# Wider rows for x, weights turned by scaled matmuls, and values placed earlier in a wavelet and window-attention kernel

**Profiler page.** The page is one execution under the profiler, slowest core; times in us unless marked ns, Lnnn a source line. Parts: engine busy times, 40 slices in busy tenths (PEclk is TensorE's granted clock), DMA queues, the critical chain, the costliest instruction groups (busy, mean ns, idle before and its releaser), DMA issues.

```text
span 504.1 us, 26236 instructions
## 1 busy us (share of the span) xinstructions
PE 428.5 (85%) x11955; PEld 250.2 (50%) x11955; DVE 399.9 (79%) x648; ACT 344.6 (68%) x497; POOL 123.6 (25%) x200
## 2 busy tenths in 40 slices
PE   0007799999989998999999998999899999998971
PEld 0006355555555466555555545646555665555540
DVE  3899786996889698879899779969886986434983
ACT  0632578867877869677876788686877788757531
POOL 7102000010362009300641036200920065006300
PEclk9999898999989999999999999999999999999996
DMA  7651160173386867688578858785867257834855
GB/s 184 135 125 45 43 170 7 35 173 96 74 144 156 206 156 119 144 195 212 86 136 196 220 100 138 176 197 144 132 139 182 66 81 153 194 92 68 158 117 166
DMA packets 30830, 67.58 MB, mean 134 GB/s; under 512 B 10112, under 2 KB 13536, under 8 KB 30496
## 3 DMA queue, kind: packets, MB, share of 16 engines
q1 hardware_dynamic: 22976, 45.66, 37.9%
q0 software_dynamic: 7168, 19.02, 21.2%
q10 hardware_dynamic: 576, 1.24, 0.8%
HBM read 31.76 MB, written 16.78 MB: 96 GB/s over the span
## 4 chain that ended last, share of the span: by engine, by line
PE 58%; SPq 8%; DVE 7%; ACT 7%; issue 5%; DMA 3%; DVEq 0%; ACTq 0%
PE scores L1177 25%; PE bank L1177 10%; SPq L357 8%; PE scores L1208 6%; PE group L1231 4%; DMA stack<-staged 3%; PE group L1237 3%; PE group L1249 3%; PE group L1284 3%; PE scores L1200 2%; ACT probs L644 2%; ACT quer L682 1%; PE bank L1134 1%; DVE values L1040 1%; PE group L1325 1%
## 5 line engine op out<-in xcount | busy, mean ns | idle before, releaser
L1177 PE MATMUL scores<-stack,w_conv 64*32 64x512 f16 x4608 | 137.8, 387 | 7.9 <-DMA stack<-staged 4.3
L393 POOL DMA_DIRECT2D x_all<-in_x x112 | 88.8, 2902 | 218.5 <-DVE x_all L989 218.5
L1177 PEld LDWEIGHTS scores<-stack,w_conv 64*32 64x32 f16 x4608 | 68.1, 93 | 82.0 <-issue 26.2
L644 ACT ACTIVATE probs<-scores,t_unit 128x1024 f32<-128x1024 f32 x64 | 71.1, 1112 | 43.9 <-PE scores L1208 43.7
L1177 PE MATMUL bank<-stack,w_conv 64*32 64x512 f16 (+1 forms) x2736 | 70.2, 346 | 4.9 <-issue 4.9
L1208 PE MATMUL scores<-quer,q_unit 32*64 32x256 f32 x1024 | 69.0, 388 | 0.2 <-issue 0.2
L1177 PEld LDWEIGHTS bank<-stack,w_conv 64*32 64x32 f16 x2736 | 58.6, 92 | 20.7 <-issue 14.6
L1051 DVE RECIPROCAL inv_sum<-group 128x256 f32<-128x256 f32 x32 | 55.8, 1744 | 14.9 <-PE group L1237 14.1
L1231 PE MATMUL group<-probs,values 128*32 128x64 f32 x2048 | 43.3, 225 | 7.9 <-DVE values L1040 5.1
L1208 PEld LDWEIGHTS scores<-quer,q_unit 32*64 32x64 f32 x1024 | 34.1, 132 | 30.0 <-issue 21.3
L1231 PEld LDWEIGHTS group<-probs,values 128*32 128x32 f32 x2048 | 32.6, 111 | 32.2 <-issue 19.1
(11 more groups left out here) (139 smaller groups left out, 616.5 us busy)
## 6 DMA issues: line engine op xcount, KB each, us to landing
x_all<-in_x SPq DMA_DIRECT2D x128, 128.0 KB, 3.3
x_all<-in_x POOLq DMA_DIRECT2D x112, 128.0 KB, 6.5
out<-x_all SPq DMA_DIRECT2D x112, 128.0 KB, 2.8
stack<-staged SPq DMA_DIRECT2D x72, 132.0 KB, 3.3
stack<-staged POOLq DMA_DIRECT2D x24, 132.0 KB
stack<-staged SPq DMA_DIRECT2D x24, 99.0 KB, 3.3
out<-x_all SPq DMA_DIRECT2D x4, 256.0 KB, 4.7
stack<-staged SPq DMA_DIRECT2D x24, 33.0 KB, 3.3
```

The costliest lines, as they stand in the source:

```text
L393: pool.dma_start(residual[C * q:C * q + C, at:at + RUN], x_rows[bass.ds(C * img.i, C), of:of + RUN], accum_op=ALU.add).then_inc(added, 16)
L644: nc.scalar.activation(probs[:, u % 2], scores[u % 2][:, :, :, :], ACT.Exp, scale=t_unit[:, :]).then_inc(exped, 1)
L1177: last = nc.tensor.matmul(bank[BANK_OF[name]][C * t:C * t + C, at:at + HW * rows], w_conv[2 * C * half:2 * C * half + 2 * C, split, pair, ...
```

**Starting point.**

| what | value |
|---|---|
| median of 3 runs | 508.42 us (506.73 to 510.65) |
| the profiled execution's own time | 505.83 us |
| its span | 504.1 us |
| TensorE matmuls busy | 428.5 us (85%) |
| VectorE busy | 399.9 us (79%) |
| ScalarE busy | 344.6 us (68%) |
| GpSimd busy | 123.6 us (25%) |
| mean granted TensorE clock | 0.977 |
| chain that ended last | PE 58%, SPq 8%, DVE 7%, ACT 7%, issue 5%, DMA 3% |
| DMA | 67.58 MB in 30830 packets, 134 GB/s |
| loads of x, issue to landing | 128 KB each, 3.3 us |
| accumulating transfers of x | 128 KB each, 6.5 us |
| stores of x | 128 KB each, 2.8 us |

**Task.**

```python
def _L0_conv_ref(x, ...):
    ll, lh, hl, hh = _dwt_haar(x)                      # four 64 x 64 bands
    filt = relu(_conv(concat([lh, hl], 1), w_high1, groups=2, pad=1))      # 3 x 3
    filt = relu(_conv(filt, w_high2))                                      # 1 x 1
    v_inp = _conv(_conv(ll, w_qkv), w_dwconv, groups=3 * C, pad=1)[:, 2 * C:]
    v = v_inp * filt + v_inp
    q, vv = windows of 8 x 8 of the rolled ll, and of v, in 4 heads of 8 channels
    qn = q / maximum(norm(q), 1e-12)
    attn = softmax((qn^T qn + bias) * temperature)
    out = _conv(roll(window_reverse(vv attn^T)), w_proj)                   # 1 x 1
    yh = relu(_conv(concat([lh, hl, hh], 1), w_highout, groups=3, pad=1))  # 3 x 3
    return _idwt_haar(out, yh[:, :C], yh[:, C:2 * C], yh[:, 2 * C:])

x = x + _L0_conv_ref(_gn(x), ...)      # _gn: mean and variance of each channel (32 groups)
```

**Change tried.**

- `load`, `store` and `add_input` move rows of 8 KB where two 4 KB pieces are neighbours both in SBUF and in HBM. Of the 16 transfers of an image 9 are left: 7 of 256 KB and, where the roll wraps, 2 of 128 KB. The first image's loads stay as they were.
- The weights are no longer scaled, copied and split on VectorE and ScalarE ahead of 54 transposes. TensorE multiplies each raw 32 x 32 tap matrix with a diagonal matrix of the inverse maxima, twice (once for each copy), in 108 matmuls into PSUM. ScalarE copies the result to the high float16 part and VectorE subtracts that to get the low one.
- The product of the two value weights and the maximum over the weights stand between the first image's first and second piece of statistics. The minimum and the small steps stay behind the bands.
- ScalarE's queue issues the second half of the first image's high fills.
- In each image `place_values(img, 0)` stands ahead of the second of two `take_high`.

```diff
-        X_DMAS = NQ * XQ // RUN
+        X_DMAS = NQ * XQ // (2 * RUN) + 1
...
+        def wide_pieces(q):
+
+            out = []
+            for at, of in pieces(q):
+                if at % (2 * RUN) and out[-1][1] + RUN == of:
+                    out[-1] = (at - RUN, out[-1][1], 2 * RUN)
+                else:
+                    out.append((at, of, RUN))
+            return out
...
-                    for at, of in pieces(q):
-                        pool.dma_start(residual[C * q:C * q + C, at:at + RUN],
-                                       x_rows[bass.ds(C * img.i, C), of:of + RUN], accum_op=ALU.add
+                    for at, of, size in wide_pieces(q):
+                        pool.dma_start(residual[C * q:C * q + C, at:at + size],
+                                       x_rows[bass.ds(C * img.i, C), of:of + size], accum_op=ALU.add
                                        ).then_inc(added, 16)
...
-                for at, of in pieces(q):
-                    sp.dma_start(x_sb[img.place][C * q:C * q + C, at:at + RUN],
-                                 x_rows[bass.ds(C * img.i, C), of:of + RUN]).then_inc(x_loaded[img.place], 16)
+                for at, of, size in wide_pieces(q):
+                    sp.dma_start(x_sb[img.place][C * q:C * q + C, at:at + size],
+                                 x_rows[bass.ds(C * img.i, C), of:of + size]).then_inc(x_loaded[img.place], 16)
...
-                for at, of in pieces(q):
-                    sp.dma_start(out_rows[bass.ds(C * img.i, C), of:of + RUN],
-                                 residual[C * q:C * q + C, at:at + RUN]).then_inc(stored, 16)
+                for at, of, size in wide_pieces(q):
+                    sp.dma_start(out_rows[bass.ds(C * img.i, C), of:of + size],
+                                 residual[C * q:C * q + C, at:at + size]).then_inc(stored, 16)
...
-            for half in range(2):
-                fill(sp, 0, half, filled)
+            fill(sp, 0, 0, filled)
             sp.wait_ge(lowed, CH)
             fill(sp, 1, 1, filled)
-            sp.wait_ge(w_turned, 1)
...
-            act.wait_ge(set_up, W_STEPS + 2)
-            for g in range(2):
-                for d in range(2):
-                    last = nc.scalar.activation(w_part[0][:, :, g, d, :], w_high[:, g], ACT.Copy)
-            last.then_inc(w_parted, 1)
+            act.wait_ge(dve_cleared, 3)
+            act.wait_ge(normed, CH)
+            fill(act, 0, 1, filled)
             square(FIRST)
+            act.wait_ge(w_turned, 1)
+            nc.scalar.activation(w_conv[:, 0, :, :, :].rearrange("p j t o -> p (j t o)"), turned_convs,
+                                 ACT.Copy).then_inc(w_copied, 1)
+            act.wait_ge(w_turned, 2)
+            nc.scalar.activation(w_gate[:, :, :].rearrange("p s o -> p (s o)"), turned_ends[:, 0:4 * C], ACT.Copy)
+            nc.scalar.activation(w_out[:, :, :].rearrange("p s o -> p (s o)"), turned_ends[:, 4 * C:8 * C], ACT.Copy,
+                                 scale=0.5).then_inc(w_copied, 1)
...
-            channel_stats(FIRST)
+            channel_stats(FIRST, range(0, 2))
+            dve.wait_ge(w_loaded, 16 * W_DMAS)
+            then(nc.vector.tensor_tensor(
+                w_raw[:, W_V, :].rearrange("p (c t) -> p c t", t=TAPS), qv_raw.unsqueeze(2).broadcast_to([C, C, TAPS]),
+                dw_raw.unsqueeze(1).broadcast_to([C, C, TAPS]), ALU.mult))
+            then(nc.vector.tensor_reduce(w_top, w_raw, AX_X, ALU.max))
+            channel_stats(FIRST, range(2, XQ // 512))
             channel_mean(FIRST, PROLOGUE)
             take_variance(PROLOGUE)
             dwt(FIRST, range(0, 1))
             channel_affine(FIRST)
             dwt(FIRST, range(1, CH))
-            dve.wait_ge(w_loaded, 16 * W_DMAS)
-            then(nc.vector.tensor_tensor(
-                w_raw[:, W_V, :].rearrange("p (c t) -> p c t", t=TAPS), qv_raw.unsqueeze(2).broadcast_to([C, C, TAPS]),
-                dw_raw.unsqueeze(1).broadcast_to([C, C, TAPS]), ALU.mult))
-            then(nc.vector.tensor_reduce(w_top, w_raw, AX_X, ALU.max))
             then(nc.vector.tensor_reduce(w_low, w_raw, AX_X, ALU.min))
             then(nc.vector.scalar_tensor_tensor(out=w_max, in0=w_low, scalar=-1.0, in1=w_top, op0=ALU.mult, op1=ALU.max))
             then(nc.vector.tensor_scalar(w_max, w_max, W_FLOOR, None, ALU.max))
             then(nc.vector.reciprocal(w_inv, w_max))
             assert done[0] == W_STEPS, done[0]
-            then(nc.vector.tensor_tensor(w_each, w_raw.rearrange("o j (c t) -> o j t c", t=TAPS),
-                                         w_inv.unsqueeze(2).unsqueeze(3).broadcast_to([C, CONVS, TAPS, C]), ALU.mult))
-            then(nc.vector.tensor_copy(w_high, w_norm))
-            for g in range(2):
-                for d in range(2):
-                    last = nc.vector.tensor_tensor(w_part[1][:, :, g, d, :], w_norm[:, g], w_high[:, g], ALU.subtract)
-            last.then_inc(w_lowed, 1)
+            then(nc.vector.tensor_tensor(w_diag, ident[0:C, 0:C].unsqueeze(1).broadcast_to([C, CONVS, C]),
+                                         w_inv.unsqueeze(2).broadcast_to([C, CONVS, C]), ALU.mult))
 
             for c in range(CH):
                 low_parts(FIRST, c)
-            dve.wait_ge(w_turned, 2)
-            turns = w_conv[:, :, :, :, :].rearrange("p s j t o -> p (s j t o)")
-            nc.vector.tensor_copy(turns[:, 0:1024], scores[0][:, :, :, :].rearrange("p a b c -> p (a b c)"))
-            turned = scores[1][:, :, :, :].rearrange("p a b c -> p (a b c)")
-            nc.vector.tensor_copy(turns[:, 1024:], turned[:, 0:CONVS * TAPS * C - 1024])
+            dve.wait_ge(w_copied, 1)
+            nc.vector.tensor_tensor(w_conv[:, 1, :, :, :].rearrange("p j t o -> p (j t o)"), turned_convs,
+                                    w_conv[:, 0, :, :, :].rearrange("p j t o -> p (j t o)"), ALU.subtract)
 
             tops = group[1][:, :, :, :].rearrange("p s w n -> p (s w n)")
             for q in range(NQ):
...
                                             NQ / AMP, None, ALU.mult)
             for at, j in ((1, W_LH), (2, W_HL), (3, W_HH)):
                 nc.vector.tensor_scalar(w_scale[:, at:at + 1], tops[:, j:j + 1], NQ / AMP / 2, None, ALU.mult)
-            nc.vector.tensor_scalar(w_scale[:, 4:5], tops[:, W_V:W_V + 1], NQ / AMP, None, ALU.mult)
-            turned = turned[:, 1024 - 8 * C:]
-            nc.vector.tensor_copy(w_gate[:, :, :].rearrange("p s o -> p (s o)"), turned[:, 0:4 * C])
-            nc.vector.tensor_scalar(w_out[:, :, :].rearrange("p s o -> p (s o)"), turned[:, 4 * C:8 * C],
-                                    0.5, None, ALU.mult).then_inc(w_ready, 1)
+            nc.vector.tensor_scalar(w_scale[:, 4:5], tops[:, W_V:W_V + 1], NQ / AMP, None, ALU.mult
+                                    ).then_inc(w_ready, 1)
             channel_stats(IMAGES[1])
...
                 take_high(img, 0, 1)
+                place_values(img, 0)
                 take_high(img, 1, 1)
-                place_values(img, 0)
...
-            pe.wait_ge(w_parted, 1)
-            pe.wait_ge(w_lowed, 1)
-            for t in range(CONVS * TAPS):
-                turned = scores[t // 32][:, :, :, :].rearrange("p a b c -> p (a b c)")
-                at = C * (t % 32)
-                last = nc.tensor.transpose(turned[:, at:at + C],
-                                           w_part[t // (3 * TAPS)][:, t % (3 * TAPS)].rearrange("o g d c -> o (g d c)"),
-                                           ident[0:C, 0:C])
+            pe.wait_ge(set_up, W_STEPS + 1)
+            w_taps = w_raw.rearrange("o j (c t) -> o j t c", t=TAPS)
+            for t in range(CONVS // 2 * TAPS):
+                for g in range(2):
+                    j = CONVS // 2 * g + t // TAPS
+                    for d in range(2):
+                        at = C * (2 * g + d)
+                        last = nc.tensor.matmul(turned_convs[at:at + C, C * t:C * t + C], w_taps[:, j, t % TAPS],
+                                                w_diag[:, j, :], start=True, stop=True, skip_group_check=True)
             last.then_inc(w_turned, 1)
...
                 if prev is None:
                     pe.wait_ge(w_ready, 1)
+                    pe.wait_ge(w_copied, 2)
```

More of the change, by code:

```diff
@@ L185, in build @@
             "p (j e) -> p j e", j=CONVS)
[L186 to L193, removed]
+        w_diag = quer[0:C, 0, 0:CONVS * C].rearrange("p (j o) -> p j o", o=C)
         rest = highs[:, :, :].rearrange("p a b -> p (a b)")
@@ L219, in build @@
         bank += [group[b][:, :, :, :].rearrange("p s w n -> p (s w n)") for b in range(2)]
+        turned_convs = scores[0][:, :, :, :].rearrange("p a b c -> p (a b c)")[:, 0:CONVS // 2 * TAPS * C]
+        turned_ends = scores[1][:, :, :, :].rearrange("p a b c -> p (a b c)")[:, 1024 - 8 * C:]
         cleared = sem("cleared")
@@ L225, in build @@
         pads_loaded = sem("pads_loaded")
-        w_lowed = sem("w_lowed")
-        w_parted = sem("w_parted")
```

(19 more changed lines are left out.)

**After the run.** New time over old: 1.0443, so slower.

The changed kernel is slower. Four runs took 529.35 us in the median (524.27 to 542.25) against 507.58 us of the kernel before (502.68 to 510.65). The ratio is 1.0443, with a 95% interval of 1.033 to 1.0556. The profiled execution took 524.27 us, with a span of 522.5 us and a mean granted clock of 0.959; before these were 505.83, 504.1 and 0.977.

The account below looks back on a forecast made before the run. Fills of `stack` were to set the first convolution's start, then TensorE, nearly always busy, its waits counting. 508.4 - 7.7 (earlier start) - 3 (values) + 1 (bias chain) gave about 498.7 us; predicted 498.5, range 493.5 to 503 us.

Parts of the forecast that it names:

- The early part: Before the first convolution: without VectorE's weight scaling and splitting, fills set the start at 46 us, not 53.66; 7.7 us gained.
- the turning of the weights: Before the first convolution: 108 matmuls one after another take 12.2 us, from about 31 to 43 us, rivalling the fills.
- Placing the values sooner: Steady state: placing the values one eviction earlier should remove 3 of 5.1 us of TensorE's waits.
- The chain that prepares the attention's bias: Behind the weights: the bias chain may give 1 us back.
- Wider rows move the same bytes: Transfers of x: TensorE waited for fills only 4.3 us in all, so wider rows are worth 0 to 1 us.
- the forecast sum: Whole kernel: 508.4 - 7.7 - 3 + 1, about 498.7 us.
- a collision with the transfers of x: Seven images: 256 KB transfers delay TensorE's fills 2.5 us each, taking 17.5 us back, to 516 us; slower over 1%: 0.04.
- The sentence that only TensorE's waits count: Steady state: TensorE is nearly always busy, so what counts is its waits.

**Why the prediction was wrong.**

The forecast was 498.5 us, faster; 529.35 us were measured.

The early part was right in direction and too small in size. Forecast was a first convolution at 46 us, 7.7 us sooner; it began at 43.53 instead of 53.66 us, 10.1 us sooner. The low parts ended at 36.5 us (forecast 37.6) and the fills landed in time for 43.5 us (forecast 44.6). The term that was missized is the turning of the weights: priced one after another at 12.2 us, the 108 matmuls took 3.67 us together, so they overlapped and the fills alone set the start.

Placing the values sooner was expected to remove 3 of 5.1 us of TensorE's waits for them. In the changed kernel 0.8 us were left; with all transfers of x put back in sixteen of 4 KB rows 2.1 us were left, exactly 3.0 less. But the time did not get shorter by it: with them put back, the kernel took 450.7 us from its first convolution to its end, and the kernel before 450.4. Waits for ScalarE's exponentials had grown from 2.3 to 4.0 us and those for the fills behind the first from 1.5 to 3.2 us. So nothing of this term is left in the time.

The chain that prepares the attention's bias, behind the weights, was to cost 1 us. TensorE's first image, from first convolution to the fills of the second, took 57.5 us (43.53 to 101.06) against 57.9 (53.66 to 111.55), so it cost nothing.

The step that failed is the one on the rows of x: "Wider rows move the same bytes", worth 0 to 1 us. They cost 33.7 us. With all transfers of x back in sixteen of 128 KB and the rest of the change kept, the kernel took 495.68 us, 2.3% faster than before; and the kernel before with only the wide transfers took 541.1 us, 5.7% slower by the ratio of its runs. This is the main cause: nine large transfers of x in place of sixteen delay the fetching of TensorE's instructions, which comes through the same DMA engines. TensorE's idle time without any releaser rose from 8.5 to 32.2 us. Each of its stalls of over 0.3 us stands where a new block of 256 instructions begins and ended 1.26 to 1.59 us after an instruction packet had come in. Behind five of the eight stalls of over 1.8 us since the first convolution the granted clock fell to half for 3.4 us or 6.8 us, and the same matmuls kept TensorE busy 10.3 us longer, an estimated 6.9 of them by the clock.

That the 495.68 us without the new transfers lie only 3 us from the forecast sum is partly luck: the earlier start gave some 9.5 us there, where 7.7 were forecast, and nothing is left in the time of the 3 us for the values.

The forecast named a collision with the transfers of x as the way to end slower, at 516 us, but with the wrong victim: it looked at the fills of `stack`. TensorE's wait for them went from 4.3 to 3.8 us. The sentence that only TensorE's waits count was sound, but I had added up those with a named releaser and passed over the "issue" lines, which already held 8.5 us before the change; one of them, 1.48 us long, ended behind an instruction packet then too.

It is shown that the new transfers cause the late fetches. Neither the row length nor the size of a transfer explains all the forms: with nine transfers of 4 KB strips the kernel took 525.52 us, with sixteen transfers of 128 KB in 8 KB rows 537.27 us. In these and the changed kernel a load took 4.9 to 5.0 us from issue to landing and an accumulating transfer 7.5 to 7.8 us, in the fast form 3.4 and 6.3 us. The rate at which bytes are handed over is not the common cause. It fits the kernels with nine transfers, whose issues take 7.14 us where sixteen took 12.69, but the sixteen of 8 KB rows were issued in 12.61 us and gave the most idle time, 41.2 us. There the same bytes kept the DMA engines busy longer, 42.4% of 536.2 us instead of 37.1% of 522.5 for SyncE's queue. What the forms have in common stays open. The Trainium skill, "DMA: Bandwidth & Descriptors", section "Queues, rings and completion order", says that each DMA engine goes round the queues that have work and drains a whole packet of one before it switches. No run here shows what such a packet was in either form.

**What to carry to other kernels.**

In a kernel whose TensorE executes tens of thousands of small instructions, its own instruction stream is a customer of the DMA engines: look for the packets of the instruction queue and for idle time with "issue" behind it before making transfers larger. Fewer, larger transfers save issues on a queue that may have time to spare, and can cost the busiest engine more; test such a change by itself, also with the parts that surely help left in. Here an idle TensorE was also paid for afterwards in clock.

**What the runs showed of the hardware.**

- Stalls for instructions stood only where a block of 256 of TensorE's instructions begins. In the changed kernel TensorE resumed 1.26 to 1.59 us after the end of an instruction packet of 16.4 KB that itself took 0.9 to 1.5 us, so a stall has a fixed tail behind the late fetch.
- A DMA issue cost its queue the same for 128 and for 256 KB: 0.79 us on GpSimd's queue, and in the median 0.42 us for a load on SyncE's. Of two strips each it was 0.85 us on GpSimd's queue (nine in 7.64 us).
- Matmuls of 32 x 32 float32 that went in turn to four column groups took 3.67 us for 108, which the profile records as 216, 0.017 us each; the transposes before, over the whole width, took 0.113 us each.
- A load of 128 KB as 16 rows of 8 KB landed in 4.9 us, as 32 rows of 4 KB in 3.4 us, each in a kernel most of whose transfers of x had this form.
